# Graph network, third layer's attention: odd units get the shift row added to their mask tile by VectorE, four tiles of exponentials, last cell's weights loaded late

## What was changed

For every odd unit VectorE first adds the shift row to the second mask tile, in place and in bf16 (`shift_mask`), two units ahead, and the logits' instruction takes that sum as its addend; TensorE's identity matmul for these units is dropped and the exponential waits for the logits alone. Even units are as before. A mask slot of an odd unit is refilled once its logits are done. U has four tiles in place of three. The two large weight matrices of the last GRU cell are no longer loaded as the layer starts, but into the space of the shift rows' source during the last head.

```diff
@@ layer3 @@
-        w = load_weights(k, ctx, [("L3_gat_W", [D, H3, D])] + gru_w("node"))
+        w = load_weights(k, ctx, [("L3_gat_W", [D, H3, D])] + gru_w("node")[2:])
...
+        late = {"L3_node_" + n: rows[:, :].bitcast(F32)[:, ds(i * 3 * D, 3 * D)] for i, n in enumerate(("WihT", "WhhT"))}
...
-            gru(k, "l3n_", w, "L3_node_", esT, hT, dg, gru_sems, 0)
+            gru(k, "l3n_", {**w, **late}, "L3_node_", esT, hT, dg, gru_sems, 0)
@@ layer3_attend @@
-        MR, UR = 3, 3
+        MR, UR = 3, 4
...
+        BY_VECTOR = (0, 1)
+        by_vector = [bool(BY_VECTOR[g % len(BY_VECTOR)]) for g in range(GROUPS * NB)]
+        by_vec_before = [sum(by_vector[:g]) for g in range(GROUPS * NB + 1)]
...
                         sp.wait_ge(s_a, g - MR + 1)
-                        sp.wait_ge(s_b, g - MR + 1)
+                        if g - MR + 1 > by_vec_before[g - MR + 1]:
+                            sp.wait_ge(s_b, g - MR + 1 - by_vec_before[g - MR + 1])
                         sp.wait_ge(s_mks[g % MR], 16 * (g // MR))
                     sp.dma_start(mk[:, g % MR, :, :], masks[jb, half]).then_inc(s_mks[g % MR], 16)
+                    if (h, half, jb) == (H3 - 1, 1, 0):
+                        sp.wait_ge(s_mp, 4 * H3)
+                        for n in late:
+                            sp.dma_start(late[n], k.io[n]).then_inc(s_late, 16)
+                sp.wait_ge(s_late, 16 * len(late))
...
                 def mask(g):
                     h, half, jb = of(g)
+                    if by_vector[g]:
+                        return
                     pe.wait_ge(s_mks[g % MR], 16 * (g // MR + 1))
...
                 def exps(g):
                     h, half, jb = of(g)
-                    act.wait_ge(s_b, g + 1)
+                    if by_vector[g]:
+                        act.wait_ge(s_a, g + 1)
+                    else:
+                        act.wait_ge(s_b, g + 1 - by_vec_before[g + 1])
...
+                def shift_mask(g):
+                    h, half, jb = of(g)
+                    if not by_vector[g]:
+                        return
+                    if jb == 0:
+                        v.wait_ge(s_m, 4 * h + 2 * half + 2)
+                    v.wait_ge(s_mks[g % MR], 16 * (g // MR + 1))
+                    bt = mk[:, g % MR, 1, :]
+                    v.tensor_tensor(bt, bt, M[:, ds(half * HALF, HALF)], ALU.add).then_inc(s_ms, 1)
+
...
+                    if by_vector[g]:
+                        v.wait_ge(s_ms, by_vec_before[g + 1])
+                        addend = mk[:, g % MR, 1, :]
+                    else:
+                        addend = M[:, ds(half * HALF, HALF)]
                     v.scalar_tensor_tensor(ps[:, g % 2, :, :].rearrange("p q c -> p (q c)"), mk[:, g % MR, 0, :], de[:, jb, h:h + 1],
-                                           M[:, ds(half * HALF, HALF)], ALU.mult, ALU.add).then_inc(s_a, 1)
+                                           addend, ALU.mult, ALU.add).then_inc(s_a, 1)
...
+                shift_mask(0)
                 logits(0)
+                shift_mask(1)
                 for g in range(GROUPS * NB):
                     h, half, jb = of(g)
                     if g + 1 < GROUPS * NB:
                         logits(g + 1)
+                    if g + 2 < GROUPS * NB:
+                        shift_mask(g + 2)
                     weighed(g)
```

More of the change, by code:

```diff
@@ L1738, in layer3 @@
         rows = k.sb(ctx, "l3_rows", [P, N], BF16)
+        late = {"L3_node_" + n: rows[:, :].bitcast(F32)[:, ds(i * 3 * D, 3 * D)] for i, n in enumerate(("WihT", "WhhT"))}
         sel = k.sb(ctx, "l3_sel", [P, H3 * P], BF16)
         layer3_maxima(k, e2, rows, sel, masks)
-        layer3_attend(k, w, hT, e2, rows, sel, masks)
+        layer3_attend(k, w, late, hT, e2, rows, sel, masks)
         with ExitStack() as c1:
@@ L2216, in _, with layer3_attend @@
                     pe.transpose(ro[:, ds(b * P, P)], rn[:, b, :], k.ident_b[:, :]).then_inc(s_rt, 1)
-def layer3_attend(k, w, hT, e2, rows, sel, masks):
+def layer3_attend(k, w, late, hT, e2, rows, sel, masks):
     with ExitStack() as ctx:
         GROUPS = 2 * H3
-        MR, UR = 3, 3
+        MR, UR = 3, 4
         hW = k.sb(ctx, "l3_hW", [P, NB, D])
@@ L2236, in layer3_attend @@
         wk = w["L3_gat_W"]
-        names = ("const", "hW_product", "hW", "M_product", "M", "logits", "masked", "exp", "weighed", "den_summed",
+        names = ("mask_shifted", "const", "hW_product", "hW", "M_product", "M", "logits", "masked", "exp", "weighed", "den_summed",
                  "weighted_sum", "acc_kept", "den_kept", "den_turned", "rden", "acc_turned", "head_added", "rden_step")
-        (s_const, s_hp, s_hw, s_mp, s_m, s_a, s_b, s_e, s_w, s_den, s_pv, s_ak, s_dk, s_dt, s_rd, s_at, s_es, s_rs) = (
+        (s_ms, s_const, s_hp, s_hw, s_mp, s_m, s_a, s_b, s_e, s_w, s_den, s_pv, s_ak, s_dk, s_dt, s_rd, s_at, s_es, s_rs) = (
             k.sem("l3a_" + n) for n in names)
         s_mks = [k.sem("l3a_masks%d" % n) for n in range(MR)]
+        s_late = k.sem("l3a_gru_weights")
+        BY_VECTOR = (0, 1)
+        by_vector = [bool(BY_VECTOR[g % len(BY_VECTOR)]) for g in range(GROUPS * NB)]
+        by_vec_before = [sum(by_vector[:g]) for g in range(GROUPS * NB + 1)]
         def of(g):
```

## The program it belongs to

```python
def _gat_head(h, node_adj, edge_adj, W, a):
    hW = h @ W
    hp = (node_adj > 0).astype(hW.dtype) @ hW
    hm = (node_adj < 0).astype(hW.dtype) @ hW
    e_plus = leaky_relu(concatenate([hp, hm], axis=1) @ a, ALPHA)[:, 0]
    e_minus = leaky_relu(concatenate([hm, hp], axis=1) @ a, ALPHA)[:, 0]
    att = where(edge_adj > 0, e_plus[None, :], NEG_INF)
    att = where(edge_adj < 0, e_minus[None, :], att)
    att = softmax(att, axis=1)
    return att * edge_adj @ hW
# the layer: three heads are averaged, then a second GRU cell takes the average
edge_support = (head0 + head1 + head2) / 3
node_output = _gru_cell(edge_support, h, node_Wih, node_Whh, node_bih, node_bhh)
```

## The kernel as it stood

| what | value |
|---|---|
| time, median of 3 (lowest to highest) | 1869.15 us (1867.75 to 1869.92) |
| the profiled execution's own time, and its span | 1867.01 us, 1865.2 us |
| mean granted TensorE clock of the span | 0.946 |
| PE, DVE, ACT busy in the whole span | 81%, 77%, 66% |
| stretch 1570 to 1620 us (attention): PE, DVE, ACT busy of 50 us | 48.93, 40.71, 21.32 |
| the same stretch: granted clock, DMA share, GB/s | 1.00, 0.57, 169 |

### Profiler output for the unedited kernel

How to read it: one execution, slowest core, us unless ns; L and a number is a source line. 1 busy time by engine, 2 the same in 40 slices (tenths; PEclk the granted TensorE clock), 3 DMA queues, 4 the chain that set the end, 5 groups by cost and what they waited for, 6 DMA issues and landing times. The chain is left out here.

```text
span 1865.2 us, 19898 instructions
## 1 busy us (share of the span) xinstructions
PE 1510.0 (81%) x6700; PEld 612.1 (33%) x6700; DVE 1435.1 (77%) x1659; ACT 1222.3 (66%) x1424; POOL 214.8 (12%) x112
## 2 busy tenths in 40 slices
PE   6998877876678886588888888848977679999996
PEld 4664323332232223222222222225532133333333
DVE  5235379999749999799999999966756757788874
ACT  6665666664469996499999999952128724444432
POOL 0000058877200000000000000020001100000000
PEclk9999989999889998799999999976989979999998
DMA  9105422222222220345454445413446335555541
GB/s 342 46 1 205 181 68 72 66 69 74 75 82 90 91 91 23 137 149 171 173 173 166 151 171 171 147 49 139 164 164 203 102 112 170 160 170 169 170 133 46
DMA packets 84668, 239.24 MB, mean 128 GB/s; under 512 B 10627, under 2 KB 16910, under 8 KB 80718
## 3 DMA queue, kind: packets, MB, share of 16 engines
q1 hardware_dynamic: 84566, 237.96, 38.2%
HBM read 201.03 MB, written 36.90 MB: 128 GB/s over the span
## 5 line engine op out<-in xcount | busy, mean ns | idle before, releaser
L2390 ACT ACTIVATE l_U<-l_ps,l_e 128x1024 f32<-128x1024 f32 x96 | 106.8, 1113 | 136.9 <-PE l_ps L2290 136.9
L2301 PE MATMUL l_acc<-l_W,l_hW 128*128 128x512 f32 x384 | 186.0, 607 | 12.5 <-DVE l_W L2441 6.0
L1519 ACT ACTIVATE l_ps<-l_X,l_ad,l_per_head 128x1024 f32<-128x1024 f32 x160 | 192.3, 1203 | 4.7 <-DVE l_X L1555 4.7
L1308 ACT ACTIVATE l_t<-l_masked,l_ad 128x1024 bf16<-128x1024 f32 x180 | 181.1, 1259 | 0.0
L1530 ACT ACTIVATE l_E<-l_ps 128x1024 f32<-128x1024 f32 x160 | 163.3, 1021 | 14.2 <-PE l_ps L1474 13.0
L979 DVE TENSOR_TENSOR_SCAN l_hs<-l_dA,l_state,l_dBu 128x512 f32<-128x512 f32 x128 | 156.8, 1266 | 16.4 <-POOL l_dBu L719 7.5
L2441 DVE TENSOR_TENSOR l_W<-l_U,adjT 128x1024 f32<-128x1024 f32 x96 | 117.4, 1223 | 60.6 <-ACT l_U L2390 60.1
L719 POOL TENSOR_TENSOR l_dBu<-adjT,l_bc 128x1024 f32<-128x1024 f32 x64 | 150.5, 2358 | 53.1 <-DVE l_hs L979 38.3
L1485 PE MATMUL l_acc<-l_E,l_V 128*32 128x512 f32 x1024 | 136.4, 604 | 23.4 <-DVE l_sums L1569 9.9
L1474 PE MATMUL l_ps<-l_BT,ident_b 128*128 128x512 bf16 x512 | 152.9, 380 | 0.0
L1471 PE MATMUL l_ps<-l_rows,ident_b 128*128 128x512 bf16 x320 | 97.7, 387 | 48.5 <-ACT l_ps L1519 37.4
(11 more groups left out here) (370 smaller groups left out, 2665.0 us busy)
## 6 DMA issues: line engine op xcount, KB each, us to landing
l_BT<-adj_masks SPq DMA_DIRECT2D x128, 512.0 KB, 3.3
l_mk<-l_masks SPq DMA_DIRECT2D x96, 512.0 KB, 3.6
adjT<-in_adjT SPq DMA_DIRECT2D x16, 1024.0 KB, 5.7
l_bc<-l_b_rows SPq DMA_DIRECT2D x64, 256.0 KB, 3.2
l_masks<-l_mk SPq DMA_DIRECT2D x32, 512.0 KB, 3.7
adj_bf<-l_adj_b SPq DMA_DIRECT2D x32, 256.0 KB, 2.0
adj_masks<-l_mask SPq DMA_DIRECT2D x16, 512.0 KB, 2.9
l_BT<-l_masks SPq DMA_DIRECT2D x16, 512.0 KB, 4.0
```

The source lines that it names most:

```text
L1308: act.activation(out, masked[:, h % 2, half, :, :].rearrange("p q c -> p (q c)"), ACT.Identity, bias=ad[:, jb, h:h + 1]).then_inc(s_t, 1)
L1519: act.activation(ps[:, g % PR, :, :].rearrange("p q c -> p (q c)"), X[:, g % XR, :], ACT.Prelu, bias=ad[:, jb, h:h + 1], scale=of_heads["e ...
L2301: mm = pe.matmul(acc[:, q, :], hW[:, jb, :], W[:, g % 2, ds(q * CH, CH)], start=jb == 0, stop=jb == NB - 1, skip_group_check=True)
```

## Forecast, written ahead of the run

A ring through VectorE and TensorE was taken to bound the attention; VectorE's 58.2 us of idling would shrink to some 11, 47 less 29 us of additions gaining 18: 1851 us, 8 times in 10 between 1842 and 1861 us.

## Measured

Run time stayed within half a per cent, down by 0.26%.

| | time, median us (lowest to highest) | ratio to before, 95% interval |
|---|---|---|
| before, beside the changed kernel | 1868.59 (1864.16 to 1870.77) | |
| changed | 1863.36 (1858.82 to 1867.44) | 0.9974 (0.9961 to 0.9986) |

A forecast was written before the change was run, and what follows sets the result against it.

The forecast's parts named there:

- a chain through VectorE and TensorE: In the attention, weighing, weighted sum, sums, odd unit's mask matmul and exponential set each pair's 5.98 us, with VectorE idling 1.22 us.
- forecast: 5.37: VectorE's time per attention pair without idling: 4.76 us, with the addition about 5.37 us.
- The addition was forecast at 0.61 us: Each of VectorE's 48 new additions was taken as half of a 1.217 us 128x2048 bf16 addition, 29 us in all.
- Counting the late weights as nothing: Loading the last GRU cell's two large weight matrices later was expected to change the time by nothing.
- the idle time left over: VectorE's idling ahead of its weighings in the attention, 58.2 us over 95 units, was to shrink to some 11 us.
- 47 - 29 = 18 us: Net gain in the attention: 47 us less idling on VectorE, minus 29 us of added additions, 18 us gained.
- such waits: Where a head or half changes in the attention, other waits remain; no separate size was given.
- The best case of the forecast: Every one of 48 attention pairs gains 0.61 us, from 5.98 to about 5.37 us, 29 us at best.
- The strongest case for slower: Mask transfers about 1.5 us late per pair stall VectorE's earlier addition, time about 1876 us; slower overall was given 0.05.
- the fourth tile is needed to keep the odd exponential from waiting: In the attention, a fourth U tile keeps the odd unit's exponential from waiting for the sums; no size given.

## Review

### Why the prediction was wrong: the direction held, the gain was under a third of the forecast

**The main cause.** After the change VectorE works without idling in 27 of the 47 pairs of units (1 of 47 before), and the 48 additions it was given are in large part paid for in time. Without the additions the kernel took 1851.9 us; with them 1863.4; with an extra instruction of the same shape beside each, 1881.8. So leaving out the odd units' mask matmuls on TensorE, with the fourth tile and the late weights, which alone gain nothing (1869.2 us), is worth 17 us (1868.9 to 1851.9), and the additions that replace the matmuls take 11.4 us of it back. Between 5 and 6 us remain, 5.2 us where the two kernels ran side by side.

**What was right.** The prediction took a chain through VectorE and TensorE to set the pace of a pair, an even and an odd unit. That was read rightly for most pairs of the first half: before the change the odd unit's mask matmul queued on TensorE behind the weighted sum and the sums of exponentials, and VectorE idled 1.22 us in a pair of 5.98 us. Without it such a pair takes 5.27 us where VectorE does not idle (forecast: 5.37). The addition was forecast at 0.61 us from half of a 128x2048 bf16 addition; it was 0.688 us busy, and 0.60 us from its start to the next instruction. This fits the Trainium skill, "VectorE: DVE Perf Modes", section "Mode 2×_1P — pack two bf16 into one 32-bit read", by which an addition of two packed bf16 tensors yields two results a cycle. The traces agree: 128x1024 elements took 0.688 us in bf16, a little over half of the 1.221 us for the multiplication of as many in fp32. Counting the late weights as nothing was right too: with them and the fourth tile alone the kernel took 1869.2 us against 1868.9.

**The step that failed is the idle time left over.** The forecast let 58.2 us of idle time ahead of VectorE's weighing shrink to 11 us and set 29 us of additions against that: 47 - 29 = 18 us. Measured, 25.2 us were left, not 11. The 58.2 us covered 95 of the 96 weighings; over all of them the idle time shrank from 60.6 to 25.2 us. That frees 35.4 us, against 28.8 us of additions (48 x 0.60 us): 6.6 us, and from the first weighing to the last the traces differ by 6.5 us (293.3 to 286.8), the medians of the whole kernel by 5.2. More idle time was left, for two reasons:

- 9.9 of the 58.2 us were one wait, ahead of the very first weighing. The change does not touch it; 8.7 us of it are still there.
- Where one of the six halves of 16 units begins or ends, other waits set the pair. In the pairs next to the five changes of half 13 us of idle time are left. The forecast named such waits, but its 11 us leave them little over 2 us beside the first wait. Pairs of 5.95 and 6.84 us there stay as long when the additions are left out, so neither VectorE's work nor the odd mask matmul sets them any more. What sets each of them was not tested apart.

The best case of the forecast, 0.61 us gained in each of 48 pairs, took one pair for all. The pair with 1.22 us of idle time was not typical: in every half but the first there are two pairs in which VectorE also puts a finished result into the output (1.03 us), and there it had idled only 0.49 and 0.18 us. An addition of 0.60 us finds no room in these: they went from 6.28 to 6.29 us and from 5.99 to 6.30 us. A pair that had been at 5.14 us went to 5.27. The first, second and sixth of the eight pairs gained under 0.2 us each, and only the last two more (6.66 to 5.95 and 7.27 to 6.84 us).

In the half of 16 units that these pairs are taken from this adds up: 50.80 us before, 49.60 after, 47.86 without the additions. The additions cost 8 x 0.60 = 4.8 us, 3.0 us of which fall into what would be idle time (6.21 us without, 3.21 with them), and 1.8 us lengthen the half; 49.60 - 47.86 = 1.74 us.

**What else was said.** The strongest case for slower, mask transfers that come 1.5 us late per pair for the earlier addition, did not happen: the additions waited 2.1 us in all for them, though the transfers' median rose from 3.6 to 4.0 us. Its price of 1876 us did not follow from its own terms either: 5.37 + 1.5 = 6.87 us a pair, 0.89 more than 5.98, is 43 us over 48 pairs. That the fourth tile is needed to keep the odd exponential from waiting was half right: with three tiles ScalarE waits 69.3 us for the sums, but the kernel takes 1864.4 us against 1863.4, which the medians don't tell apart; from the third weighing to the last the traces differ by 2.6 us (282.3 against 279.7).

"Perfetto Trace Analysis" of the Trainium skill, section "Optimizing Scalar/DVE Operations", says that where VectorE is saturated, moving some of its work to ScalarE or even GpSimd may make sense. No run here moves work off VectorE; this change goes the other way. VectorE had slack in the mean (81% busy in the stretch from 1570 to 1620 us before the change, TensorE 98%), but only 0.49 and 0.18 us ahead of the weighings in the pairs named, less than an addition takes.

### What to carry to other kernels

When work moves from a full engine to one with idle time, don't take that engine's idle time from one typical period or as a total: list it period by period, take out waits at the start, and let the moved work fill only the gap of its own period; what exceeds the gap is added to the time. Here, with one engine 98% and the other 81% busy, the trade was poor: of 17 us gained by leaving work out on one, 11 us went to the other.
To price such a trade, leave the moved work out, and then double it: the two runs show what was freed and what the receiver pays.

### What the runs showed of the hardware

TensorE's granted clock at the start of the attention differed from one profiled execution to the next: in the first 6 us from the first weighing (the product with the adjacency that VectorE forms for each unit) it was 0.99 before the change (first pair 4.88 us) and 0.50, that is 1.2 of 2.4 GHz, after it (first pair 7.10 us). Ahead of that TensorE ran at 0.50 in both, 10.00 us busy of 13 before and 9.15 of 13 after. With the changed kernel and three tiles of exponentials it was 1.00 there and the pair 5.42 us; with all mask matmuls kept 0.72 and 6.28 us, with the additions left out 0.65 and 6.33 us, with them doubled 0.50 and 7.10 us. So the level there was not tied to the additions.

At the start of the last GRU cell the first two matmuls took 1.10 us before and 2.04 us after, which made that start 2.2 us longer; the granted clock from that start on was 1.00 in 8.5 us before and 0.79 in 11 us after:

```profile
1829.52 1.10 PE L1973 MATMUL l3n_gp<-l_esT,w_L_node_WihT 128*128 128x512 f32 x2 [0.99 <-PEq L2491]
...
1826.12 2.04 PE L1974 MATMUL l3n_gp<-l_esT,l_rows 128*128 128x512 f32 x2 [0.99 <-PEq L2527]
```

Here the runs do fall into two groups: 2.04 or 2.05 us in the three kernels with the additions (the changed one, with three tiles, with the additions doubled), 1.10 us in the three without them. With one profiled execution of each this is a hint, not shown, that the changed kernel loses some 2 us of its gain there. The two places each cost the profiled execution of the changed kernel about 2.2 us, and its attention began 2.2 us later than before the change, after layers whose code is the same. So its span (1864.1 us) lies only 1.1 us under that of before (1865.2), while the medians differ by 5.2 us: differences of this size are read from the stretch that changed and from medians, not from two spans. The attention from its third weighing to its last repeats well: it took 288.4 us both before the change and with all mask matmuls kept, and 279.7 us after it. Of these 8.7 us the medians show 5.2; where the rest goes was not settled, nor whether the changed kernel meets the lower clock more often.
